# One kernel on eight cores: its last loads, its store, its first load and its epsilon changed

### What does this kernel compute?

```python
h = jnp.maximum(_layernorm(x, axis=-1), 0.0)             # x: 5120 x 64
# first layer (nu = 2048 users, the rest items):
u = par_u[0] * par_u[1] * (diag_u[:, None] * ego_u @ W_u) + ego_u
i = par_i[0] * par_i[1] * (diag_i[:, None] * ego_i @ W_i) + ego_i
e = jnp.concatenate([u, i], axis=0)
h = adj @ (adj.T @ e)                                    # adj: 5120 x 5120, f32
mu, var = jnp.mean(h, axis=-1, keepdims=True), jnp.var(h, axis=-1, keepdims=True)
out = (h - mu) * jax.lax.rsqrt(var + LN_EPS) * ln_gamma + ln_beta + res
x = x + out
# second layer: edges under a threshold are pruned; with these inputs none is left,
# and it adds relu(0) = 0. A flag (greatest |adj| against a bound) decides that on the chip.
```

### Which lines change?

SyncE no longer waits for the load three before between loads; it no longer issues the store, and ends with a wait for the last tile. ScalarE issues the store. x and the small operands come in one array and one DMA of 1.46 MB, ahead of the first tile, in place of eight DMAs of x between the first tiles and one for the weights. Epsilon enters the layer norm of the end as a 65th column in the accumulators, sqrt(D * LN_EPS), which the sum of squares takes in; gamma is multiplied by sqrt(D) once at the start, so that neither scaling nor adding epsilon is left in the last steps. Some accumulators change their bank for it.

```diff
@@ -98,8 +98,6 @@
 EDGE_AT = [(panel, OB) for panel in range(1, len(PANELS))]
 ROWS_AT = {(panel, (2 + j) * OB): (2 * j, 2) for panel in range(1, len(PANELS)) for j in range(PANELS[panel - 1] // P // 2)}
 TOP_AT = (LATE, 5 * OB)
-
-GATHER_AT, NEAR = UNITS.index((len(PANELS) - 2, 6 * OB, OB)), 3
 COPY_ROWS_AT, FOLD_AT = (len(PANELS) - 1, 2 * OB), (len(PANELS) - 1, 4 * OB)
 
 CHUNKS = [(2 * BANK * c, 2 * BANK, 2 * (c % 4)) for c in range(N // (2 * BANK))]
@@ -1594,7 +1592,7 @@
         m = Memory(nc, k.buffers_at)
         self.slab_v = [[i[f"slab{c}"][OWN * at:OWN * (at + cols)].rearrange("(p b n) -> p b n", p=P, b=OB)
                         for at, cols in zip(PANEL_AT, PANELS)] for c in range(CORES)]
-        self.x_v = i["x_turned"]
+        self.x_v = i["x_and_small"]
         self.ring = [m.new(f"own_ring{r}", [P, TILE]) for r in range(SLOTS)]
 
         turned = [m.new(f"own_turned{r}", [P, 2 * PER, OWN]) for r in range(2)]
@@ -1602,11 +1600,12 @@
         self.turned += [turned[LATE % 2][:, at:at + cols // P, :] for at, cols in zip(LATE_AT[LATE:], PANELS[LATE:])]
         self.greatest_of = self.turned[:LATE] + [turned[LATE % 2][:]]
         self.emb = m.new("own_emb", [P, NB, D])
-        x_at = m.take(4 * NB * D)
-        self.x = m.at("own_x", x_at, [P, NB, D])
+        x_at = m.take(4 * (NB * D + SMALL))
+        self.x_and_small = m.at("own_x_and_small", x_at, [P, NB * D + SMALL])
+        self.x = self.x_and_small[:, 0:NB * D].rearrange("p (b d) -> p b d", d=D)
         self.h = m.new("own_h", [P, PART, D])
         self.centred = m.new("own_centred", [P, PART, D])
-        self.squares = m.new("own_squares", [P, PART, D])
+        self.squares = m.new("own_squares", [P, PART, D + 1])
         self.h_t = [m.new(f"own_h_t{j}", [D, cols]) for j, cols in enumerate((BANK, (PART - PER) * P))]
         self.h2_t = m.new("own_h2_t", [P, OWN])
 
@@ -1617,9 +1616,8 @@
         self.ident = m.new("own_ident", [P, P])
         self.fold, self.centre = m.new("own_fold", [P, D]), m.new("own_centre", [P, D])
         self.centre2 = m.new("own_centre2", [P, 2, D])
-        self.eps = m.new("own_eps", [P, 1])
-
-        self.small = m.new("own_small", [P, SMALL])
+
+        self.small = self.x_and_small[:, NB * D:NB * D + SMALL]
         self.w = [self.small[0:D, j * D:(j + 1) * D] for j in range(2)]
         self.beta, self.gamma = self.small[:, 2 * D:3 * D], self.small[:, 3 * D:4 * D]
         self.diag, self.par = self.small[:, 4 * D:4 * D + NB], self.small[:, 4 * D + NB:SMALL]
@@ -1638,7 +1636,7 @@
     nc, i, o = k.nc, k.i, OwnRows(k)
     loaded = [k.sem_list(f"own_tile_loaded{nth}", SLOTS) for nth in range(NTHS)]
     tile_used = k.sem("own_tile_used")
-    x_loaded, weights = k.sem_list("own_x_loaded", PARTS), k.sem("own_weights_loaded")
+    x_loaded = k.sem("own_x_loaded")
     constants, vector_own = k.sem("own_constants_made"), k.sem("own_vector_own")
     var_ready, root_ready, h_ready = k.sem("own_var_ready"), k.sem("own_root_ready"), k.sem("own_h_ready")
     ht_done, ht_copied, hw_done, e_ready = k.sem("own_ht_done"), k.sem("own_ht_copied"), k.sem("own_hw_done"), k.sem("own_e_ready")
@@ -1648,12 +1646,12 @@
     rows_done, greatest_done = k.sem("own_rows_done"), k.sem("own_greatest_done")
     top_ready, top_turned, top_read = k.sem("own_top_ready"), k.sem("own_top_turned"), k.sem("own_top_read")
     h2_out, h2_done, h2_squared, h2_root = k.sem("own_h2_out"), k.sem("own_h2_done"), k.sem("own_h2_squared"), k.sem("own_h2_root")
-    x1_ready = k.sem("own_x1_ready")
-
-    PANEL_BANK = (2, 3, 2, 3, 2, 4, 3)
-    HT_BANKS, HW_BANK, EDGE_BANK, TURN_BANKS = (4, 5), 3, 5, (6, 7)
+    x1_ready, eps_set = k.sem("own_x1_ready"), k.sem("own_eps_set")
+
+    PANEL_BANK = (2, 4, 2, 5, 4, 5, 2)
+    HT_BANKS, HW_BANK, EDGE_BANK, TURN_BANKS = (4, 5), 3, 3, (6, 7)
     ROW_BANKS, TOP_BANK = (0, 1), EDGE_BANK
-    H2_BANKS = (0, 1, 2, 6, 7)
+    H2_BANKS = (4, 5, 6, 7, 0)
     ROW_COLS = OWN // len(ROW_BANKS)
     LAST = len(PANELS) - 1
 
@@ -1682,22 +1680,17 @@
         slot, _, nth, used = PLACES[u]
 
         at_least(sp, tile_used, used)
-        if u >= GATHER_AT:
-            near_slot, _, near_nth, _ = PLACES[u - NEAR]
-            sp.wait_ge(loaded[near_nth][near_slot], LOADED_AT[u - NEAR])
         slab, b = first // OB, first % OB
         sp.dma_start(tile(u), o.slab_v[slab][panel][:, b:b + n, :]).then_inc(loaded[nth][slot], 16)
 
     def sync_stream(sp):
+        sp.dma_start(o.x_and_small[:], o.x_v).then_inc(x_loaded, 16)
         for u in range(len(UNITS)):
-            if u < PARTS:
-                sp.dma_start(o.x[:, blocks(u), :], o.x_v[:, blocks(u), :]).then_inc(x_loaded[u], 16)
-            if u == 0:
-                sp.dma_start(o.small[:], i["small"]).then_inc(weights, 16)
             load_tile(sp, u)
 
-        sp.wait_ge(x1_ready, OB)
-        sp.dma_start(k.out_v, o.rest[:]).then_inc(k.first_stored, 16)
+
+        last_slot, _, last_nth, _ = PLACES[-1]
+        sp.wait_ge(loaded[last_nth][last_slot], LOADED_AT[-1])
 
     def gpsimd_stream(pool):
         link = Chain(pool, constants)
@@ -1705,7 +1698,6 @@
         nc.gpsimd.memset(o.top_one[:], 0.0).then_inc(k.begun, 1)
         link(nc.gpsimd.memset(o.ident[:], 0.0))
         link(nc.gpsimd.memset(o.fold[:], 0.0))
-        link(nc.gpsimd.memset(o.eps[:], LN_EPS))
 
 
         for tensor, base, cols in ((o.ident, 0, P), (o.fold, 0, D), (o.fold, -D, D)):
@@ -1717,6 +1709,9 @@
         for h in range(2):
             rows = slice(D * h, D * h + D)
             link(nc.gpsimd.tensor_copy(o.centre2[rows, h, :], o.centre[rows, :]))
+
+        pool.wait_ge(x_loaded, 16)
+        link(nc.gpsimd.tensor_scalar(o.gamma, o.gamma, math.sqrt(D), None, ALU.mult))
 
     def copy_own(act, u):
         panel = UNITS[u][0]
@@ -1768,13 +1763,17 @@
         root(act, 0)
         root(act, 1)
         scalar_units(act, range(len(UNITS)))
+        act.wait_ge(eps_set, 2)
         for b in range(OB):
 
             act.wait_ge(h2_done, b + 1)
-            nc.scalar.activation(o.squares[:, b, :], k.bank(H2_BANKS[b], D), ACT.Square, accum_out=o.h2_ssq[:, b:b + 1])\
+            nc.scalar.activation(o.squares[:, b, :], k.bank(H2_BANKS[b], D + 1), ACT.Square, accum_out=o.h2_ssq[:, b:b + 1])\
               .then_inc(h2_squared, 1)
         act.wait_ge(h2_squared, OB)
-        nc.scalar.activation(o.h2_sd[:], o.h2_ssq[:], ACT.Sqrt, bias=o.eps[:], scale=1.0 / D).then_inc(h2_root, 1)
+        nc.scalar.activation(o.h2_sd[:], o.h2_ssq[:], ACT.Sqrt).then_inc(h2_root, 1)
+
+        act.wait_ge(x1_ready, OB)
+        act.dma_start(k.out_v, o.rest[:]).then_inc(k.first_stored, 16)
 
     def read_edge(dve, panel):
         halves, m = CHUNKS_OF[panel], CHUNK[panel] // P
@@ -1793,12 +1792,12 @@
             shape = [P, PART, D]
             x, mean, var, rstd, tmp = o.x[:, b, :], o.mean[:, b], o.var[:, b], o.root[:, b], o.tmp[:, b]
 
-            dve.wait_ge(x_loaded[part], 16)
+            dve.wait_ge(x_loaded, 16)
             link(nc.vector.reduce_sum(mean, x, AX.X))
             link(nc.vector.tensor_scalar(mean, mean, 1.0 / D, None, ALU.mult))
             link(nc.vector.tensor_tensor(o.centred[:], x, mean.unsqueeze(2).to_broadcast(shape), ALU.subtract))
-            link(nc.vector.tensor_tensor(o.squares[:], o.centred[:], o.centred[:], ALU.mult))
-            link(nc.vector.reduce_sum(var, o.squares[:], AX.X))
+            link(nc.vector.tensor_tensor(o.squares[:, :, 0:D], o.centred[:], o.centred[:], ALU.mult))
+            link(nc.vector.reduce_sum(var, o.squares[:, :, 0:D], AX.X))
             nc.vector.tensor_scalar(var, var, 1.0 / D, LN_EPS, ALU.mult, ALU.add).then_inc(var_ready, 1)
             dve.wait_ge(var_ready, part + 1)
 
@@ -1819,7 +1818,7 @@
 
         def scale_diag():
 
-            dve.wait_ge(weights, 16)
+            dve.wait_ge(x_loaded, 16)
             link(nc.vector.tensor_tensor(o.par_product[:, 0:1], o.par[:, 0:1], o.par[:, 1:2], ALU.mult))
             link(nc.vector.tensor_tensor(o.par_product[:, 1:2], o.par[:, 2:3], o.par[:, 3:4], ALU.mult))
             by_slab = o.diag.rearrange("p (s b) -> p s b", b=OB)
@@ -1848,6 +1847,11 @@
             nc.vector.tensor_reduce(o.top_one[:], k.bank(TOP_BANK, P, rows=slice(0, 1)), AX.X, ALU.max).then_inc(top_read, 1)
             dve.wait_ge(top_read, 1)
             link(nc.vector.tensor_scalar(k.flag[:], o.top_one[:], NO_EDGE_BELOW, None, ALU.is_ge))
+
+        def set_eps(first, count):
+
+            at = H2_BANKS[first] * BANK + D
+            nc.vector.memset(k.ps[:, at:at + (count - 1) * BANK + 1:BANK], math.sqrt(D * LN_EPS)).then_inc(eps_set, 1)
 
         norm(0)
         scale_diag()
@@ -1864,17 +1868,21 @@
         flag()
         for panel in range(LATE, LAST):
             read_edge(dve, panel)
-        ssq, sd, inv, tmp = o.h2_ssq, o.h2_sd, o.h2_inv, o.tmp[:, 0:OB]
+        dve.wait_ge(own_copied, groups_before(len(PANELS)))
+        set_eps(0, 4)
 
         dve.wait_ge(rows_done, LAST)
```

(20 more changed lines are left out.)

### What does the profiler show before the change?

How to read it: one execution, slowest core, us unless ns; L and a number is a source line. 1 busy time by engine, 2 the same in 40 slices (tenths; PEclk the granted TensorE clock), 3 DMA queues, 4 the chain that set the end, 5 groups by cost and what they waited for, 6 DMA issues and landing times.

```text
span 332.5 us, 3362 instructions; the slowest of 8 cores (330.1 to 332.5 us)
## 1 busy us (share of the span) xinstructions
PE 272.7 (82%) x1431; PEld 127.5 (38%) x1431; DVE 74.5 (22%) x149; ACT 43.4 (13%) x99; POOL 2.5 (1%) x15
## 2 busy tenths in 40 slices
PE   0579899998999796579979765999685999999983
PEld 0446344343533231153423213533221445547563
DVE  4632776617015000000600000034000006010003
ACT  1204211101500000051000002400000322000002
POOL 3000000000000000000000000000000000000000
PEclk9999999997999899979997998999979999999995
DMA  7999999999999999999999999999999999998940
GB/s 175 322 338 335 338 342 343 339 341 342 339 338 340 337 338 350 345 345 339 352 333 344 340 345 347 342 344 347 339 347 330 344 332 340 349 317 257 317 160 25
DMA packets 9811, 106.74 MB, mean 321 GB/s; under 512 B 1088, under 2 KB 2368, under 8 KB 4544
## 3 DMA queue, kind: packets, MB, share of 16 engines
q1 hardware_dynamic: 9792, 106.49, 94.8%
HBM read 106.32 MB, written 0.16 MB: 320 GB/s over the span
## 4 chain that ended last, share of the span: by engine, by line
DMA 56%; PE 36%; DVE 4%; ACT 2%; issue 1%; SPq 0%; DVEq 0%; ACTq 0%
DMA own_ring<-slab 54%; PE ps L1926 25%; PE ps L1913 5%; PE ps L1903 3%; DMA own_x<-x_turned 2%; ACT own_turned L1731 2%; DVE own_emb L1818 1%; DVE own_h L1816 1%; PE ps L2006 1%; PE ps L1940 1%; PE ps L1894 0%; PE ps L1954 0%; ACT own_wide L1739 0%; DVE own_rest L1885 0%; ACT own_h_t L1752 0%
## 5 line engine op out<-in xcount | busy, mean ns | idle before, releaser
L1926 PE MATMUL ps<-own_ring,own_emb 128*64 128x512 f32 (+1 forms) x880 | 194.6, 579 | 31.0 <-DMA own_ring<-slab 25.3
L1926 PEld LDWEIGHTS ps<-own_ring,own_emb 128*64 128x64 f32 x880 | 65.7, 141 | 139.1 <-issue 90.9
L1913 PE MATMUL ps<-own_ident,own_ring 128*128 128x128 f32 x200 | 33.7, 316 | 21.8 <-DMA own_ring<-slab 16.4
L1786 DVE COPY own_edge<-ps 128x512 f32<-128x512 f32 (+2 forms) x7 | 3.8, 540 | 199.1 <-PE ps L1940 171.7
L1913 PEld LDWEIGHTS ps<-own_ident,own_ring 128*128 128x128 f32 x200 | 25.0, 159 | 33.9 <-issue 12.8
L1731 ACT ACTIVATE own_turned<-ps 128x512 f32<-128x512 f32 (+1 forms) x55 | 28.7, 557 | 28.6 <-PE ps L1913 28.2
L1739 ACT ACTIVATE own_wide<-ps 128x512 f32<-128x512 f32 (+1 forms) x7 | 3.8, 536 | 202.3 <-PE ps L1926 202.3
L1838 DVE TENSOR_REDUCE own_greatest<-own_turned 128x1 f32<-128x5120 f32 x5 | 27.4, 5479 | 5.4 <-ACT own_turned L1731 5.4
L1954 PE MATMUL ps<-own_turned,own_edge 128*64 128x320 f32 x152 | 26.5, 434 | 0.0
L1954 PEld LDWEIGHTS ps<-own_turned,own_edge 128*64 128x64 f32 x152 | 12.8, 137 | 12.7 <-issue 8.4
L1903 PEld LDWEIGHTS ps<-own_small,own_h_t 64*128 64x128 f32 x80 | 10.5, 205 | 6.8 <-issue 6.8
(11 more groups left out here) (52 smaller groups left out, 49.3 us busy)
## 6 DMA issues: line engine op xcount, KB each, us to landing
own_ring<-slab SPq DMA_DIRECT2D x31, 2560.0 KB, 31.1
own_ring<-slab SPq DMA_DIRECT2D x8, 1280.0 KB, 31.6
own_ring<-slab SPq DMA_DIRECT2D x15, 640.0 KB, 7.1
own_ring<-slab SPq DMA_DIRECT2D x1, 1536.0 KB, 12.4
own_x<-x_turned SPq DMA_DIRECT2D x8, 160.0 KB, 22.5
own_ring<-slab SPq DMA_DIRECT2D x1, 1024.0 KB, 8.2
own_ring<-slab SPq DMA_DIRECT2D x1, 384.0 KB, 5.3
own_ring<-slab SPq DMA_DIRECT2D x1, 256.0 KB, 3.1
```

Source lines behind the costliest of these rows:

```text
L1913: done = nc.tensor.transpose(k.bank(TURN_BANKS[n % 2], P, m * P), tile(u)[:, at, c:c + P], o.ident[:])
L1926: done = nc.tensor.matmul(k.bank(PANEL_BANK[panel], cols, rows=slice(D * half, D * half + D)), o.emb[:, b, :], tile(u)[:, at, q * cols:(q ...
```

### How long did it take before?

| | |
|---|---|
| time, median of 3 runs | 334.11 us (334.09 to 335.18) |
| the profiled execution, its own time | 334.32 us |
| its span, slowest core (core 1) | 332.5 us (330.1 to 332.5 over the cores) |
| TensorE matmul busy | 272.7 us, 82% |
| VectorE / ScalarE / GpSimd busy | 74.5 / 43.4 / 2.5 us |
| DMA | 106.74 MB, mean 321 GB/s |
| chain that ended last, by share | DMA 56%, TensorE 36%, VectorE 4%, ScalarE 2% |

### What was predicted before the run?

The prediction took the kernel as bound by its load stream up to 290 us, with TensorE nearly always busy behind that. Its terms, -0.5 - 0.2 - 0.3 = -1.0 us, gave 333.1 us, range 331.3 to 335.0 us.

### Did it help?

Change in run time: -0.82%.

The changed kernel takes 331.73 us (median of 10 runs, 330.52 to 332.12) against 334.24 us for the kernel before beside it: a ratio of 0.9918, 95% interval 0.9901 to 0.9935. It is 0.8% faster.

The account below looks back on a forecast made before the run.

Parts of the forecast that it names:

- this term: Loads behind 290 us: taking out the waits saves 3.2 us of loading, of which -0.5 us was set for the end.
- the bound itself: From 290 to 318.1 us TensorE idles only 1.0 + 0.35 us, so at most 1.35 us can reach the end.
- The fear that the imbalance of the DMA engines would eat the gain: At the last loads: without waits, uneven DMA engines may just show up behind the last load; hence only -0.5 us.
- the rival: At the end: unthrottled DMA engines drift, last tiles land bunched, about 336 us; slower by over 0.5% had chance 0.14.
- The epsilon term: Behind the last tile: the step that scales and adds epsilon goes, 0.18 us and its hand-over, together -0.2 us.
- x in one DMA: At the start: fewer, longer packets for x and the weights save perhaps 0.3 us of the load stream.
- The landing: At the start: all of x may land at about 8.13 us, read as its first part's time, or 1 to 2 us later.
- a late start: Start of the products: TensorE's slack in the middle, 58.33 us busy of 70, takes up x landing later.
- The store changes its queue, not its place: 0 us: At the end: issuing the store from another queue leaves its place as it was, 0 us.

### Why was the prediction right in range and wrong in two terms?

The forecast was 333.1 us, within 0.5% as the likeliest case; measured were 331.73 us, 0.8% faster. The direction and the range hold; the size was 1.0 us for 2.5 us, so the measured time fell in the case held second in likelihood (faster by over 0.5%, 0.36).

**The main cause of the outcome is the removal of the waits between the last 10 loads.** With the 10 waits replaced by idle ones, and nothing else changed, the kernel before went from 341.42 to 339.23 us (ratio 0.9947, interval 0.9928 to 0.9966), three quarters of the 0.9931 of the whole change on the same chip. In the traces of the kernel before and the changed kernel the loads of 290 to 310.9 us go from 273 to 305 GB/s to 334 to 353 GB/s, the last products on tiles end at 319.1 for 321.1 us on average over the cores, and no load is left in the last part of the chain.

**The step that failed is the size of this term: at most 1.35 us of the loading saved were to reach the end, and 0.5 us were set.** At the ratio of the kernel with idle waits (0.9947) the waits were worth 1.8 us of 334.24 us, with an interval of 1.1 to 2.4 us, which leaves out 0.5 us and not 1.35 us. That the bound itself was drawn wrong the traces show. It was TensorE's idle time from 290 to 318.1 us on one core, taken as if the last tile had landed there. It had not: of the kernel before, SyncE issued the last load at 318.13 us, it landed at 321.2 us, and the last 30 matmuls on tiles took 4.0 us with a wait for a tile among them, where they take 3.6 us in the changed kernel. These 0.4 us lie behind the bound. They also do not show as idle: of the 4.03 us TensorE counts as busy for 3.99. And the idle time differs by core: from 290 to 320 us it was 0.8 to 2.8 us, 1.6 us on average.

**The fear that the imbalance of the DMA engines would eat the gain behind the last load was unfounded, and so was the rival's time (336 us), but not its picture.** The rival had the last tiles land bunched, with two tiles left for TensorE behind the last landing. On the slowest cores TensorE did work for 2.3 us behind the last landing in the changed kernel (318.5 to 320.75 us), and for 0.9 us before. But the last load landed 2.8 us earlier, and TensorE had no wait for tiles ahead of it, so nothing was lost.

**The epsilon term** was set at -0.2 us. In the trace the step is gone, 0.20 us with its hand-over. Alone this part measured 0.9978 (0.9955 to 1.0002), which is compatible with it and not clear of zero.

**x in one DMA** was set at -0.3 us. Alone, with SyncE's program kept at its length, it measured 0.9978 (0.9951 to 1.0005), 0.7 us with an interval that holds both 0 and 0.3 us; no run shows what longer packets save. The landing was read wrong: the 8.13 us were those of the second part of x, and the first had landed at 3.6 us. The forecast that a late start is taken up in the middle holds: the first products on tiles start at 22.95 us for 20.98 us, and the time does not show it.

**"The store changes its queue, not its place: 0 us"** is right as a sum (2.7 for 2.6 us from its issue to the end) and missed what stands around it. Behind the store every engine branches over the second layer. SyncE's program became shorter by 18 instructions, and its length sets whether a page of instructions comes early, 9 to 32 us before the end; where none comes, SyncE stands 2.7 to 4.0 us behind its branch in place of 0.4 to 0.5 us. Taking the final wait out of the changed kernel costs 4.0 us (342.79 for 338.79 us), more than the whole change brings. An idle wait in its place gives 0.9920 against the kernel before, the same as the real one. The prediction had no term for the final wait at all, so that the changed kernel kept the 2.7 us from the store to the end was luck as far as the prediction goes.

**The clock had no term either.** The last 20 matmuls took 2.99 us on average over the cores before and 2.65 us in the changed kernel, at mean granted clocks from 0.68 to 1.00 in their windows. That is 0.3 us of the pair of profiles, and no run ties it to the change.

What stays open is the rule. SyncE programs of 872 and 890 instructions had 2.6 to 2.8 us from the store to the end, those of 871, 880 and 882 had 5.9 to 6.2 us. Neither a page border at one place nor the time of SyncE's arrival explains all of them. That SyncE is the engine that stands, and where, is shown by its own instructions. That the early page holds the target of its branch is argued from when it is fetched, not shown from its contents.

### What carries over to other kernels?

A throttle on the last loads is worth testing by itself, even where the compute engine looks fully busy: a busy share can contain waiting that a faster supply takes out. Before a bound is drawn at the last load of a chain, look when the last load was issued. Where a program ends in a branch, compare the time from the last store to the end of the span, and the count of instruction fetches there, in every variant; a few instructions more or less on one engine moved it by 3.3 to 3.6 us here. The gap behind the branch on each engine says which one stands. Before a part is called harmful, run it once with the program padded to its old length by waits that are already met.

### What did the runs show of the hardware that was not expected?

- From the issue of the store to the end it took 2.6 to 2.8 us or 5.9 to 6.2 us on the slowest cores of all eleven profiles, nothing between; with the length of SyncE's instruction stream restored, the long end went away both times that this was tried.
- SyncE's next instruction starts 0.4 to 0.5 us behind its taken branch in the seven profiles with 2.6 to 2.8 us, on all eight cores, and 2.7 to 4.0 us behind it in the four with 5.9 to 6.2 us; the other engines take 0.1 to 0.5 us in all.
- An early fetch of one 8 KB page of instructions, 9 to 32 us before the end, goes with the short end in every profile and on every core (kernel before 318.2 us, changed kernel 319.6 us, waits out with equal length 304.7 us, idle final wait 308.8 us, all on core 1); without it five 8 KB pages in place of four are fetched behind the store.
- Effects of single parts did not add up: waits out alone 1.0037 and x in one alone 1.0078, and the whole change, which holds both, 0.9931. With the length kept they do, within their intervals: 0.9947, 0.9978 and 0.9978.
